# Moving four gather groups into the preparation, and joining moments, batch-norm constants and last stage in one block

## The edit

The preparation loads its edge lists straight from the inputs instead of from padded copies, in parallel on two queues; the source indices are turned first, and GpSimd then issues the gathers of groups 0 to 3 (16 indirect DMAs) inside the preparation, into buffers that outlive it. Stage A's GpSimd starts with group 4. The order of VectorE's work in the preparation changes, and one copy (`src_col`) goes.

Stage C, the batch-norm constants and stage D become one block. Their buffers no longer share memory; the constants' PSUM lies in D's output tile. SyncE issues D's loads right behind C's. VectorE prepares D's unit 0 ahead of the constants, PE transposes it ahead of the constants' matmuls, and D's hidden products wait only for their inputs; the weight halves (`vx_hi` and so on) are made at the start of C. The bodies of C's and D's loops are the same as before.

```diff
+        xg_a = [fills.enter_context(nc.sbuf_tensor(f"xg_a{b}", [P, TG, D], f32)) for b in range(NB)]
+        gat_a = sems("a_rows_gathered")
...
+                    sp.wait_ge(tails_ok, 2)
+                    sp.dma_start(dst_t[0:FULL, :], rows(dst[0:FULL * 2 * P])).then_inc(dst_in, 16)
+                    sp.dma_start(dst_t[FULL:TQ, 0:TAIL], line(dst[FULL * 2 * P:E])).then_inc(dst_in, 16)
+                    sp.wait_ge(tails_ok, 3)
...
+                    pool.wait_ge(idx_ok, 1)
+                    for b in range(NB):
+                        for j in range(TG):
+                            at = b * TG + j
+                            pool.indirect_dma_start(xg_a[b][:, j, :], None, x[:, :],
+                                                    bass.IndirectOffsetOnAxis(ap=src_idx[:, at:at + 1], axis=0)
+                                                    ).then_inc(gat_a[b], 16)
+                        if b == 0:
+                            pool.memset(part_is[:, :], 1.0).then_inc(g_step, 1)
+                            pool.wait_ge(g_step, PARTS_SET)
...
+                    act.wait_ge(tails_ok, 1)
+                    act.dma_start(src_t[0:FULL, :], rows(src[0:FULL * 2 * P])).then_inc(src_in, 16)
+                    act.dma_start(src_t[FULL:TQ, 0:TAIL], line(src[FULL * 2 * P:E])).then_inc(src_in, 16)
+                    act.wait_ge(tails_ok, 4)
...
-                    rows = lambda a: a.rearrange("(q n) -> q n", n=2 * P)
-                    act.dma_start(src_t[:, :], rows(src_s)).then_inc(idx_loaded, 16)
-                    act.dma_start(dst_t[:, :], rows(dst_s[1:EP + 1])).then_inc(idx_loaded, 16)
-                    act.dma_start(nxt_t[:, :], rows(dst_s[2:EP + 2])).then_inc(idx_loaded, 16)
-                    act.dma_start(prv_t[:, :], rows(dst_s[0:EP])).then_inc(idx_loaded, 16)
...
+                    dve.memset(src_t[TAIL_ROW:TQ, :], 0).then_inc(tails_ok, 1)
+                    dve.memset(dst_t[TAIL_ROW:TQ, :], N).then_inc(tails_ok, 1)
+                    dve.memset(nxt_t[TAIL_ROW:TQ, :], N).then_inc(tails_ok, 1)
+                    dve.memset(prv_t[TAIL_ROW:TQ, :], N)
+                    dve.memset(prv_t[0:1, 0:1], -1).then_inc(tails_ok, 1)
+
+                    dve.wait_ge(src_in, 32)
+                    dve.tensor_copy(src_f[:, :], src_t[:, :]).then_inc(src_f_ok, 1)
+                    dve.wait_ge(pe_step, SRC_TURNED)
+                    for j in range(2):
+                        last = dve.tensor_copy(src_idx[:, j:TILES:2], ps_i[j][:, 0:TQ])
+                    last.then_inc(idx_ok, 1)
+
+                    dve.wait_ge(dst_in, 16 * 7)
+                    dve.tensor_copy(dst_f[:, :], dst_t[:, :])
+                    step(dve.tensor_tensor(again_p[:, :], dst_t[:, :], prv_t[:, :], ALU.is_equal))
+                    dve.tensor_copy(same_u[:, :], again_p[:, :]).then_inc(same_ok, 1)
...
-                    dve.wait_ge(idx_loaded, 16 * 12)
-                    dve.tensor_copy(src_f[:, :], src_t[:, :])
-                    dve.tensor_copy(dst_f[:, :], dst_t[:, :])
-                    step(dve.tensor_tensor(same[:, :], dst_t[:, :], nxt_t[:, :], ALU.is_equal))
-
-                    dve.scalar_tensor_tensor(put_f[:, :], same[:, :], float(SKIP), dst_f[:, :], ALU.mult,
-                                             ALU.add).then_inc(idx_f, 1)
-                    dve.wait_ge(pe_step, IDX_TURNED)
-                    for k, t in enumerate((src_idx, put_idx)):
-                        for j in range(2):
-                            dve.tensor_copy(t[:, j:TILES:2], ps_i[2 * k + j][:, 0:TQ])
+                    dve.wait_ge(pe_step, DEG_TURNED)
                     for j in range(2):
-                        dve.tensor_copy(src_col[:, j:TILES:2], ps_i[j][:, 0:TQ])
...
-        def gather(pool, table, idx, idx_copied, rows, gat, summed, n, b, f):
+        def gather(pool, table, idx, idx_copied, rows, gat, summed, n, b, f, ahead=0):
 
             wait(pool, summed, n - NB + 1)
-            pool.wait_ge(idx_copied, n + 1)
+            pool.wait_ge(idx_copied, n + 1 - ahead)
...
-                        gather(pool, x[:, :], idx, idx_copied, xg, gat, summed, n, b, f)
-
-                    def body(t):
-                        staged(GROUPS, get, t, 3)
-                    for n in range(3):
-                        get(*unit(n))
-                    pipeline(pool, GROUPS, body)
+                        gather(pool, x[:, :], idx, idx_copied, xg, gat, summed, n, b, f, NB)
+                    pipeline(pool, GROUPS, lambda t: staged(GROUPS, get, t, NB))
...
-                    for n in range(NB + 1):
-                        indices(*unit(n))
+                    indices(*unit(NB))
...
-                @block.tensor
-                def _(pe):
-                    pe.wait_ge(vs, 2)
-                    pe.transpose(psT[0:DE, 0:P], gx[:, D:YW], ident[:, :]).then_inc(t_done, 1)
...
-                    pe.wait_ge(pr_done, 1)
-                    for k in range(2):
-                        hk = slice(k * P, (k + 1) * P)
-
-                        pe.matmul(psM[:, k:k + 1], vgx[:, hk], ones[:, :], start=True, stop=False)
-                        pe.matmul(psM[:, k:k + 1], vge[:, hk], ones[0:DE, :], start=False, stop=True)
-                        pe.matmul(psM[:, 2 + k:3 + k], vx[:, hk], gx[:, YW:FW], start=True, stop=False)
-                        pe.matmul(psM[:, 2 + k:3 + k], ve[:, hk], ge[:, DE:DE + 1], start=False, stop=True)
-                        last = pe.matmul(psM[:, 4 + k:5 + k], vu[:, hk], u_col[:, :], start=True, stop=True)
-                    last.then_inc(q_done, 1)
...
-                    step(dve.tensor_scalar(gx[:, :], psG[:, 0:FW], 1.0 / N, None, ALU.mult))
-                    step(dve.tensor_scalar(ge[:, :], e_gram[:, :], 1.0 / N, None, ALU.mult))
-                    for w, hi, lo in ((vx, vx_hi, vx_lo), (ve, ve_hi, ve_lo)):
-                        step(dve.tensor_copy(hi[:, :], w[:, :]))
-                        step(dve.tensor_tensor(lo[:, :], w[:, :], hi[:, :].bitcast(f32), ALU.subtract))
-                    dve.wait_ge(t_done, 1)
-                    step(dve.tensor_copy(gex[:, :], psT[0:DE, 0:P]))
-                    dve.wait_ge(vg_done, 1)
-                    dve.tensor_tensor(vgx[:, :], psX[:, 0:H], vx[:, :], ALU.mult)
-                    dve.tensor_tensor(vge[:, :], psE[0:DE, 0:H], ve[:, :], ALU.mult).then_inc(pr_done, 1)
-                    dve.wait_ge(q_done, 1)
...
+            psG, psTn, psM = psO[:, 0:FW], psO[:, 2 * P:3 * P], psO[:, 3 * P:3 * P + 6]
+            psXn, psEn = psO[:, 512:512 + H], psO[:, 512 + H:1024]
...
+                for w, hi, lo in ((vx, vx_hi, vx_lo), (ve, ve_hi, ve_lo)):
+                    dve.tensor_copy(hi[:, :], w[:, :]).then_inc(halves, 1)
+                dve.wait_ge(halves, 2)
+                for w, hi, lo in ((vx, vx_hi, vx_lo), (ve, ve_hi, ve_lo)):
+                    dve.tensor_tensor(lo[:, :], w[:, :], hi[:, :].bitcast(f32), ALU.subtract).then_inc(halves, 1)
...
+            def n_tensor(pe):
+                pe.wait_ge(vs, GX)
+                pe.transpose(psTn[0:DE, :], gx[:, D:YW], ident[:, :]).then_inc(t_done, 1)
+                pe.matmul(psXn[:, :], gx[:, 0:D], vx[:, :], start=True, stop=False)
+                pe.wait_ge(vs, GEX)
+                pe.matmul(psXn[:, :], gex[:, :], ve[:, :], start=False, stop=True)
+                pe.matmul(psEn[0:DE, :], gx[:, D:YW], vx[:, :], start=True, stop=False)
+                pe.matmul(psEn[0:DE, :], ge[:, 0:DE], ve[:, :], start=False, stop=True).then_inc(vg_done, 1)
+                for k in range(2):
+                    hk = slice(k * P, (k + 1) * P)
+                    pe.matmul(psM[:, 2 + k:3 + k], vx[:, hk], gx[:, YW:FW], start=True, stop=False)
+                    pe.matmul(psM[:, 2 + k:3 + k], ve[:, hk], ge[:, DE:DE + 1], start=False, stop=True)
+                pe.wait_ge(pr_done, 1)
+                for k in range(2):
+                    hk = slice(k * P, (k + 1) * P)
+
+                    pe.matmul(psM[:, k:k + 1], vgx[:, hk], ones[:, :], start=True, stop=False)
+                    last = pe.matmul(psM[:, k:k + 1], vge[:, hk], ones[0:DE, :], start=False, stop=True)
+                last.then_inc(q_done, 1)
+
+            def n_scalar(act):
+                act.wait_ge(vs, 7)
+                act.activation(bvar[:, :], bvar[:, :], ACT.Sqrt).then_inc(n_std, 1)
+
+            count = [0]
+
+            def n_step(dve, ins):
+
+                count[0] += 1
+                ins.then_inc(vs, 1)
+                dve.wait_ge(vs, count[0])
+
+            def n_moments(dve):
+                dve.wait_ge(m_done, UNITS)
+                n_step(dve, dve.tensor_scalar(gx[:, :], psG[:, :], 1.0 / N, None, ALU.mult))
+                n_step(dve, dve.tensor_scalar(ge[:, :], e_gram[:, :], 1.0 / N, None, ALU.mult))
+                dve.wait_ge(t_done, 1)
+                n_step(dve, dve.tensor_copy(gex[:, :], psTn[0:DE, :]))
+
+            def n_weigh(dve):
```

(275 more changed lines are left out.)

613 lines of the change are left out of this document (198 added, 415 removed).

## The program it belongs to

```
# layer 0
x_t = scatter_mean((x0 @ W1 + b1)[src] -> dst);  x1 = relu(layer_norm(x_t, g1, be1))
x_t = scatter_mean((x1 @ W2 + b2)[src] -> dst);  x2 = relu(layer_norm(x1 + x_t, g2, be2))
h0  = layer_norm(x + (x2 @ Wo + bo + x0))
# layer 1
e_aggr = segment_sum(edge_attr, dst) / max(count, 1)
h = concat([h0, e_aggr, u[batch]]) @ V1 + c1          # 50000 x 256
h = relu((h - mean(h)) * rsqrt(var(h) + eps) * gamma + beta)   # moments over all nodes
out = layer_norm(h0 + h @ V2 + c2)
```

## The kernel as it stood

| | |
|---|---|
| time, median of 3 runs | 1618.54 us (1618.25 to 1621.1) |
| the profiled execution's own time | 1626.34 us |
| its span in the profile | 1623.9 us |
| PE busy | 1294.4 us (80%), 8875 matmuls |
| DVE busy | 1264.8 us (78%) |
| ACT busy | 1114.4 us (69%) |
| POOL busy | 701.0 us (43%), 690 instructions |
| DMA | 309.81 MB, mean 191 GB/s |
| mean granted TensorE clock | 0.861 of full speed |

### Profiler output for the unedited kernel

The page is one execution under the profiler, slowest core; times in us unless marked ns, Lnnn a source line. Parts: engine busy times, 40 slices in busy tenths (PEclk is TensorE's granted clock), DMA queues, the critical chain, the costliest instruction groups (busy, mean ns, idle before and its releaser), DMA issues. The chain is left out here.

```text
span 1623.9 us, 36823 instructions
## 1 busy us (share of the span) xinstructions
PE 1294.4 (80%) x8875; PEld 1179.4 (73%) x8875; DVE 1264.8 (78%) x4838; ACT 1114.4 (69%) x3112; POOL 701.0 (43%) x690
## 2 busy tenths in 40 slices
PE   0576676377888888877738888779999999999998
PEld 0454455277777777766637677679999999999997
DVE  5678888477677676766459999569999999999997
ACT  0455555377777777744439999648878887888887
POOL 2777777367777777777610000012222222222221
PEclk9856756588888888887659999879999999999999
DMA  3689999544444444443169999254454444544451
GB/s 94 227 293 320 318 311 311 149 124 138 134 137 138 135 134 133 130 112 113 59 251 363 345 349 349 96 195 177 179 182 170 173 180 174 181 179 170 174 181 53
DMA packets 187618, 309.81 MB, mean 191 GB/s; under 512 B 50828, under 2 KB 119150, under 8 KB 184604
## 3 DMA queue, kind: packets, MB, share of 16 engines
q1 hardware_dynamic: 152635, 239.09, 43.2%
q0 software_dynamic: 21952, 43.39, 9.2%
q10 hardware_dynamic: 12981, 26.76, 4.3%
HBM read 207.81 MB, written 106.36 MB: 193 GB/s over the span
## 5 line engine op out<-in xcount | busy, mean ns | idle before, releaser
L1527 POOL TENSOR_TENSOR hb_d<-F_d,c_bc 128x640 f32<-128x640 f32 (+1 forms) x79 | 121.3, 1536 | 665.6 <-DVE F_d L1641 665.6
L1587 ACT ACTIVATE aH_d<-psH_d,bn_shift,bn_scale 128x320 f32<-128x320 f32 x314 | 182.2, 614 | 62.7 <-ACT o_d L1610 37.5
L544 POOL DMA_INDIRECT xg_b<-x_by_slot,idx_b x196 | 187.7, 958 | 86.4 <-issue 62.9
L556 POOL DMA_INDIRECT y_e_by_node<-ye_b,pidx_b x196 | 195.4, 997 | 65.7 <-issue 63.8
L544 POOL DMA_INDIRECT xg_a<-in_x,idx_a x196 | 192.1, 980 | 72.5 <-issue 53.6
L1371 PE MATMUL psG<-H_c 128*128 128x225 f32 (+1 forms) x782 | 171.5, 367 | 56.6 <-ACT H_c L1342 56.6
L1371 PEld LDWEIGHTS psG<-H_c 128*128 128x128 f32 (+1 forms) x782 | 144.2, 192 | 83.8 <-ACT H_c L1342 54.8
L1569 PE MATMUL psO_d<-v,aH_d 128*128 128x128 f32 x1564 | 193.7, 279 | 1.1 <-ACT aH_d L1587 1.1
L1569 PEld LDWEIGHTS psO_d<-v,aH_d 128*128 128x128 f32 x1564 | 189.0, 191 | 1.6 <-issue 1.2
L1610 ACT ACTIVATE o_d<-v_d,nmr_d,r_d 128x128 f32<-128x128 f32 x391 | 159.3, 482 | 40.8 <-DVE nmr_d L1683 40.8
L1342 ACT ACTIVATE H_c<-H_c,h_s,h_r 128x128 f32<-128x128 f32 x391 | 158.6, 481 | 0.0
(11 more groups left out here) (228 smaller groups left out, 3822.6 us busy)
## 6 DMA issues: line engine op xcount, KB each, us to landing
y_e_by_node<-fill_ye SPq DMA_DIRECT2D x23, 1904.0 KB
F_c<-y_e_by_node SPq DMA_DIRECT2D x78, 560.0 KB, 4.6
F_d<-y_e_by_node SPq DMA_DIRECT2D x78, 560.0 KB, 3.9
xb_c<-in_x SPq DMA_DIRECT2D x78, 320.0 KB, 3.4
xb_d<-in_x SPq DMA_DIRECT2D x78, 320.0 KB, 2.9
out<-o_d ACTq DMA_DIRECT2D x78, 320.0 KB, 2.2
x_by_slot<-x_a SPq DMA_DIRECT2D x49, 256.0 KB, 3.0
x1r_b<-x_by_slot SPq DMA_DIRECT2D x49, 256.0 KB
```

The source lines that it names most:

```text
L544: pool.indirect_dma_start(rows[b][:, j, :], None, table, bass.IndirectOffsetOnAxis(ap=idx[b][:, j:j + 1], axis=0)).then_inc(gat[b], 16)
L556: pool.indirect_dma_start(table, bass.IndirectOffsetOnAxis(ap=idx[b][:, j:j + 1], axis=0), rows[b][:, j, :], None, bounds_check=top, oob_i ...
L1527: pool.tensor_tensor(hb[b][0:pr, 0:rr, :], F[b][0:pr, 0:rr, 0:D], bc(c2_bc[0:pr, :], pr, rr), ALU.add).then_inc(hb_done, 1)
L1587: act.activation(aH[b % 2][:, k, cols], psH[k][:, 0:w], ACT.Relu, bias=bn_shift[:, k:k + 1], scale=bn_scale[:, k:k + 1]).then_inc(a_done, 1)
```

## Expected

Stage A was taken as bound by GpSimd issuing gathers and stage D by PE. Minus 21 us before and in stage A and minus 19 us between C and D sum to minus 40 us: 1578 us, between 1569 and 1589 us.

## Timing with the edit

Faster: a run takes 1.8% less time than it did.

The changed kernel took 1591.16 us (median of 4, 1587.44 to 1592.64) against 1619.82 us before: a ratio of 0.9816 (95% interval 0.9801 to 0.9832), 28.7 us less. The forecast was 1578 us, 1569 to 1589 us. The profiled execution after the change took 1591.06 us, its span was 1589.3 us. The profiled execution before took 1626.34 us, 6.5 us over the median of its runs, so the two traces lie further apart (34.6 us) than the medians; places are read from the traces, the total from the medians. The changed kernel was not run again beside them.

A forecast was written before the change was run, and what follows sets the result against it.

The forecast's parts named there:

- The first term: Preparation and stage A: loading source rows directly and gathering early was to save 21 us, plus or minus 3.
- Gathers start near 7 to 8 us: Preparation: source rows loaded directly should let GpSimd's gathers start near 7 to 8 us instead of 34.44 us.
- The preparation ends near 31 us, group 4 starts near 33 us: Preparation into stage A: gathers and VectorE's chain end near 31 us; group 4 waits for first transposes, near 33 us.
- Sixteen gathers done early are worth 20 us: Stage A, bound by GpSimd issuing gathers: 16 at 1.25 us each, 20 us, already done when it opens.
- Stage A opens earlier, minus 21 us in all: Stage A opens about 2 us earlier with 20 us of gathering done: minus 21 us, plus or minus 3.
- Full DMA engines might delay the gathers: Stage A keeps DMA engines 0.90 busy at 308 GB/s; earlier groups and table fills may delay gathers by some us.
- The hand-over is worth 19 us, plus or minus 2: Between C and D: the 26.7 us gap shrinks to the constants' chain, 7 to 8 us, perhaps a 1 us stall.
- Stage D might lose its clock without the pause: Stage D: granted 0.9 instead of 1.00 without the idle stretch, its 550 us of products would grow some 60 us.

## Afterwards

### Why the prediction was right in its mechanism and missed the time

**The main cause of the measured 28.7 us** is the joined end: the kernel before with only stages C, constants and D joined took 1599.64 us, 22.7 us less than the kernel before in the same set of runs (1622.37 us, ratio 0.9860). The rest, 6 to 8.5 us (28.7 less 22.7, or 1599.64 less 1591.16), is what is left of the gathers moved into the preparation after the preparation itself had become longer. With the new preparation and the joined end, but the gathers put back into stage A, the kernel took 1607.17 us: 7.5 us more than with the old preparation (1599.64 us). Stage A's first gather stood at 40.87 us there, with the old preparation at 33.98 us: VectorE's 6.8 us of work on the bias rows, which it had done while it waited for the edge lists, now came behind them. The early gathers then brought some 15 to 16 us, down to 1591.16 us.

**Where the missing 11 us went.** The forecast took 21 us from the preparation and stage A and 19 us from the hand-over between C and D, 1578 us in all. The first term failed: the preparation brought 6 to 8.5 us instead of 21, because its loads came late. Three of the new direct loads carry 97 rows each. While only such loads were under way, 0.06 of the 16 DMA engines were busy, one part in sixteen, at 23 GB/s, and the loads shared that rate: two of them need an estimated 8.6 us (199 KB at 23 GB/s). Issued from 1.25 us on, the source rows were used at 10.50 us and the destinations at 17.52 us. With each cut into 96 rows and 1, they were used at 4.17 and 5.77 us, and the kernel took 1581.93 us, 9.2 us less than the changed kernel. With the copies in DRAM held back instead, so that they could not be in the loads' way, it took 1592.46 us (one run).

With the loads cut, the time is inside the forecast range, and the ratio of 0.9758 to before is 39 us on 1620, against the 40 us of the forecast. That the sum comes so close is in part luck: by the times, the preparation is then worth 17.7 us (1599.64 less 1581.93) against 21, and the joined end 22.7 us against 19.

The Trainium skill has the rule: "DMA: Bandwidth & Descriptors", in "Why a DMA increments its semaphore by 16 and not by 1", says that a hardware-queue DMA is spread over the largest number of engines up to 16 that divides the slowest dimension of both sides; its example is that 127 partitions go to a single engine. 97 is prime as well, and 96 divides by 16. The traces agree: 0.06 of the engines with 97 rows, 0.55 in a like stretch with 96. Before the change the loads had 98 rows, which divides by 14; the stretch with them (7.60 to 10.00 us) had a share of 0.69 at 195 GB/s.

Point by point:

- *Gathers start near 7 to 8 us.* This is the step that failed, a mis-sized term. The forecast took the landing of the first load (64 KB in 128 rows, used at 3.87 us) as the price of a load of this size and did not look at the number of rows. The first gather came at 12.25 us; with the loads cut, at 5.92 us.
- *The preparation ends near 31 us, group 4 starts near 33 us.* Measured 40.2 and 42.44 us; with the loads cut 30.0 and 34.19 us. VectorE's chain was late in starting, not too long: an end near 31 us leaves it some 23 us from loads near 8 us, and it took 22.7 us from the first use of the destinations (17.52 to 40.20 us), 24.3 us with the loads cut (5.77 to 30.02 us). In the changed kernel it ended the block. GpSimd's gathers took 23.7 us (12.25 to 35.96 us), 20 us with 3 of set-up in the forecast.
- *Sixteen gathers done early are worth 20 us.* Right in mechanism: putting them back moved stage B's first gather by 18.7 us and the time by 15 to 16 us. The 18.7 us are less than 20, since the version without early gathers started its first at 40.87 us, 1.6 us ahead of where group 4 stood (42.44 us). Why the time moved 3 us less than that is open.
- *Stage A opens earlier, minus 21 us in all.* Measured minus 12.2 us at stage B's first gather (307.60 to 295.36 us); with the loads cut minus 21.5 us (286.07 us). The trace of the kernel before is one of an execution 6.5 us over the median; against the kernel with the joined end alone (306.18 us) the two are minus 10.8 and minus 20.1 us.
- *Full DMA engines might delay the gathers.* They did not. The pace stayed at 40 gathers in 50 us at a DMA share of 0.92, and 8.25 us saved in front of stage A by the cut loads arrived behind it as 9.3 us.
- *The hand-over is worth 19 us, plus or minus 2.* Measured 21.6 us in the traces, 22.7 us alone. The chain from reading the moments to the last weighted product was forecast at 7 to 8 us and took 5.1 us. PE came into it straight from stage C: its granted clock was 1.00 from 1028 to 1034 us (2.4 GHz), where in the separate block it was 0.71 from 1042 to 1047 us and 0.50 (1.2 GHz) from 1047 to 1054 us, and the first pair of 128x256 products took 0.60 us instead of 1.22 us. The stall behind it was forecast at 1 us and measured at 2.28 us. It does not show in the total against the kernel before: from D's first hidden product to the end that kernel took 555.1 us and the changed one 555.3 us, since D before began at a granted clock of 0.51 (1068.7 to 1075 us).
- *Stage D might lose its clock without the pause.* It did not: the granted clock was 1.00 from 1050 to 1090 us with PE busy all 40 us. It was lower only around the 2.28 us wait, 0.93 from 1034 to 1040 us and 0.68 from 1040 to 1044 us.

What stays open: of the preparation's 21 us some 3 us are missing by the times even with the loads cut, while the traces give the 20.1 us above in front of stage B. That is within what executions of one kernel differ by (with the loads cut 1577.77 to 1584.35 us). Whether the bias rows, made again in front of the destinations, would bring the changed preparation to its end earlier was not tried; the load of their input was issued only at 11.35 us.

### What to carry to other kernels

Check the row count of every transfer that something waits for: read straight from the input as 97 rows and a tail, the destinations were used no earlier than through padded copies of 98 rows (17.52 against 17.44 us), and cutting 97 into 96 and 1 gave 9 us back. When work is moved ahead of a barrier, price what now ends last there; here the early gathers were issued by 35.96 us and GpSimd had to wait for VectorE, which ended the block at 40.20 us. Work that does not need a load belongs in front of the wait for it: 6.8 us of it had moved behind. The barriers between these stages cost the last stage's whole filling, loads and first preparation included, so joining them was worth the idle time of PE, which bounds the last stage, some 22 us, and not the length of the barriers.

### What the runs showed of the hardware beyond that

- Loads of 97 rows held up the engine that issues them: the small load behind them on SyncE took 6.62 us to issue, and 0.26 us with the loads cut:

```profile
3.28 0.26 SPq L295 DMA_DIRECT2D nxt_t<-in_dst  x1
```

- Some instructions of VectorE and GpSimd hold each other up. A VectorE product of 128x2 took 0.16 us before (first row) and 1.53 us after the change, where it started 0.03 us after a GpSimd addition (second row) and ended with it (1036.81 and 1036.79 us). It took 1.53 to 1.54 us in all five kernels with the joined end:

```profile
1054.10 0.16 DVE L1446 TENSOR_TENSOR bvar<-mq 128x2 f32<-128x2 f32 x1
...
1035.25 1.54 POOL L1552 TENSOR_TENSOR hb_d<-F_d,c_bc 128x640 f32<-128x640 f32 x1 [6.62 <-DVE F_d L1667]
```

  It lies on the way to the scale and shift, and so is some 1.4 of the 2.28 us that PE waits (an estimate: 1.53 less 0.16 us). The Trainium skill, "GPSIMD Engine Reference", "Key points", says that GpSimd shares its SBUF interfaces with VectorE and that they contend when a VectorE instruction has two SBUF inputs; this one has. Not every such pair is slowed: a VectorE comparison of 98x256 with two SBUF inputs took its usual 0.42 us at 19.48 us, while GpSimd filled a row from 19.03 to 20.48 us. The other way round, the gather issued at 34.40 us took 1.56 us instead of 0.94 while VectorE copied the fill row (33.67 to 35.27 us). That the wait goes when the addition is moved was not tried.
